# The place of the layernorm's four products in VectorE's step

### Which function is being tuned?

```python
def attn_layer(x, Wqkv, qs, ksc, Wo):
    qkv = x @ Wqkv
    ...
    q = l2norm(q) * qs
    k = l2norm(k) * ksc
    ...                                     # rotary on q and k
    out = local_attention(q, k, v)          # windows of 32, 16 heads of 64
    ...
    return out @ Wo

def ffn_layer(x, g, bln, W1, b1, W2, b2):
    mu = x.mean(-1, keepdims=True)
    var = ((x - mu) ** 2).mean(-1, keepdims=True)
    xn = (x - mu) / jnp.sqrt(var + 1e-05) * g + bln
    hg = xn @ W1 + b1
    a, gate = jnp.split(hg, 2, -1)
    return a * jax.nn.gelu(gate, approximate=False) @ W2 + b2

for i in range(DEPTH):                      # DEPTH = 6
    x = attn_layer(shift_tokens(x), ...) + x
    x = ffn_layer(shift_tokens(x), ...) + x
```

### What was edited?

VectorE's four layernorm products, with their two waits, move within the step: they stood ahead of the mixed product, and now they stand last, behind the gelu products of chunks 0 and 1. No operation is added or taken away, and the other engines' programs are as they were.

```diff
                     if p2:
                         cosine(p2, K, k_normed, k_cos)
-                    if pair(m3):
-                        dve.wait_ge(rstd_done, m3.M + 1)
-                        if m3.l is not 0 or m3.at > 1:
-                            dve.wait_ge(xnt_psum, m3.M)
-                        for s in range(BATCH):
-                            for half, src in enumerate((xb[:, s, m3.j + 1, 0:64], small_ps[:, s * 64:(s + 1) * 64])):
-                                dve.tensor_scalar(xn[:, s, half * 64:(half + 1) * 64], src, mean_var[:, s, 0:1], rstd[:, s:s + 1],
-                                                  ALU.subtract, ALU.mult).then_inc(xn_done, 1)
                     if t:
...
                     if pair(m5):
                         for i in range(2):
                             hidden(m5, i, 3 * m5.M + i + 2)
+                    if pair(m3):
+                        dve.wait_ge(rstd_done, m3.M + 1)
+                        if m3.l is not 0 or m3.at > 1:
+                            dve.wait_ge(xnt_psum, m3.M)
+                        for s in range(BATCH):
+                            for half, src in enumerate((xb[:, s, m3.j + 1, 0:64], small_ps[:, s * 64:(s + 1) * 64])):
+                                dve.tensor_scalar(xn[:, s, half * 64:(half + 1) * 64], src, mean_var[:, s, 0:1], rstd[:, s:s + 1],
+                                                  ALU.subtract, ALU.mult).then_inc(xn_done, 1)
 
                 looped(dve, step, -3)
```

### What does the profiler show before the change?

The page is one execution under the profiler, slowest core; times in us unless marked ns, Lnnn a source line. Parts: engine busy times, 40 slices in busy tenths (PEclk is TensorE's granted clock), DMA queues, the critical chain, the costliest instruction groups (busy, mean ns, idle before and its releaser), DMA issues. The chain is left out here.

```text
span 2106.8 us, 52514 instructions
## 1 busy us (share of the span) xinstructions
PE 1869.6 (89%) x20373; PEld 1362.4 (65%) x20373; DVE 1665.7 (79%) x2496; ACT 1372.5 (65%) x2231; POOL 1209.0 (57%) x996
## 2 busy tenths in 40 slices
PE   4166689999999999998999998999998999999994
PEld 2144456767776677676777776777776677767774
DVE  7986578888886888887888886888886888878874
ACT  3043367777775777776777776777776777767763
POOL 2224376666665666665666665666665666656641
PEclk7598899999999999999999999999999999999998
DMA  0002022223222223222223222223223232222220
GB/s 26 11 0 83 1 59 70 62 54 80 72 70 55 64 57 90 65 60 65 59 58 85 71 53 64 60 62 82 72 50 71 55 79 72 71 55 60 57 61 21
DMA packets 95219, 124.23 MB, mean 59 GB/s; under 512 B 28012, under 2 KB 42288, under 8 KB 95024
## 3 DMA queue, kind: packets, MB, share of 16 engines
q1 hardware_dynamic: 95024, 121.55, 22.9%
HBM read 20.03 MB, written 1.05 MB: 10 GB/s over the span
## 5 line engine op out<-in xcount | busy, mean ns | idle before, releaser
L1409 POOL TENSOR_TENSOR local_roped<-local_roped,local_turned 128x1024 f32<-128x1024 f32 x192 | 453.9, 2364 | 167.2 <-DVE local_roped L1466 152.1
L1402 POOL TENSOR_TENSOR local_turned<-local_normed,local_tables 128x512 f32<-128x512 f32 x384 | 500.4, 1324 | 0.1
L1400 POOL TENSOR_TENSOR local_hold_p<-all_zero 128x1 f32<-128x1 f32 x192 | 117.5, 612 | 491.1 <-DVE local_normed L1460 485.6
L1454 DVE TENSOR_REDUCE local_sums<-local_squares 128x16 f32<-128x1024 f32 x192 | 233.3, 1215 | 191.8 <-ACT local_squares L1295 191.8
L1089 PE MATMUL psum<-front_wqkv,local_xs_t 128*128 128x512 f32 x768 | 370.8, 606 | 1.5 <-DVE local_probs L1508 0.8
L1098 PE MATMUL psum<-front_wqkv,local_xs_t 128*128 128x512 f32 x384 | 204.0, 613 | 64.3 <-DVE local_hid_t L1471 44.1
L1333 ACT COPY front_k_t<-psum 64x1024 f32<-64x1024 f32 x192 | 193.0, 1005 | 92.9 <-PE psum L1102 91.8
L1466 DVE TENSOR_TENSOR local_roped<-local_normed,local_tables 128x1024 f32<-128x1024 f32 x192 | 238.4, 1242 | 12.4 <-DVE local_normed L1460 4.2
L1460 DVE TENSOR_TENSOR local_normed<-psum,local_rnorm 128x1024 f32<-128x1024 f32 x192 | 231.2, 1204 | 11.4 <-ACT local_rnorm L1302 11.0
L1295 ACT ACTIVATE local_squares<-psum 128x1024 f32<-128x1024 f32 x192 | 196.4, 1023 | 52.3 <-PE psum L1089 49.9
L1370 ACT COPY local_q_t<-psum 128x1024 f32<-128x1024 f32 x96 | 97.2, 1013 | 193.5 <-PE psum L1102 193.5
(11 more groups left out here) (207 smaller groups left out, 3224.7 us busy)
## 6 DMA issues: line engine op xcount, KB each, us to landing
front_v_span<-local_v_rows SPq DMA_DIRECT2D x576, 128.0 KB, 2.4
front_v_span<-local_v_rows SPq DMA_DIRECT2D x380, 64.0 KB, 2.0
front_wqkv<-in_L_ffn_Wqkv SPq DMA_DIRECT2D x18, 512.0 KB, 3.7
front_wo<-in_L_ffn_Wo SPq DMA_DIRECT2D x6, 512.0 KB, 4.8
front_w<-in_L_ffn_W SPq DMA_DIRECT2D x6, 341.0 KB
rwkv_xin<-in_L_attn_x SPq DMA_DIRECT2D x2, 512.0 KB, 4.0
all_rotary<-in_rotary SPq DMA_DIRECT2D x1, 1024.0 KB, 6.7
out<-final_y SPq DMA_DIRECT2D x2, 512.0 KB, 3.2
```

Of the source, the lines that this page charges most:

```text
L1402: pool.tensor_tensor(heads(turned[:])[:, :, half:half + HALF], heads(normed[:, which, t.s, :])[:, :, HALF - half:HEAD_DIM - half], tab[:, ...
L1409: pool.tensor_tensor(roped[:, which, t.s, :], roped[:, which, t.s, :], turned[:], ALU.add).then_inc(roped_done, 1)
L1454: dve.tensor_reduce(sums[:, which, t.s, :], heads(squares[:, which, :]), AX.X, ALU.add).then_inc(summed, 1)
```

### How long did it take before?

| what | number |
|---|---|
| median of 3 timed runs | 2108.18 us (2106.82 to 2112.9) |
| profiled execution, its own time | 2108.58 us |
| its span | 2106.8 us |
| TensorE busy (PE) | 1869.6 us, 89% |
| VectorE busy (DVE) | 1665.7 us, 79% |
| ScalarE busy (ACT) | 1372.5 us, 65% |
| GpSimd busy (POOL) | 1209.0 us, 57% |
| mean granted TensorE clock | 0.96 |
| layernorm products from PSUM, L1517 | 96 of 334 ns |
| layernorm products from SBUF, L1517 | 96, shortest 301, median 311, longest 2158, mean 1171 ns |
| reduction of squares, L1454 | 192 of 1215 ns |
| floor of the sums, L1456 | 192 of 237 ns (0.17 us in the step shown) |
| gelu products, L1471 | 144 of 475 ns |

### Did it help?

The edit cost 2.0% of the run time.

The change makes the kernel slower: 2152.36 us, median of 4 runs (2149.07 to 2157.63), against 2108.94 us before (median of 4 runs, 2106.82 to 2112.9). The ratio is 1.0204, with a 95% interval of 1.0189 to 1.0219; by the medians 43.4 us were lost. The span of the profiled executions went from 2106.8 to 2150.8 us, 44.0 us longer.

The account below looks back on a forecast made before the run. TensorE was taken to bound the kernel; the projection starting 0.85 us later per border, net of the vanished 1.0 us wait, makes 37 us over 44 borders: 2145 us, range 2131 to 2158, chance of slower 0.87.

Parts of the forecast that it names:

- The wait of 1.0 us at the first half of the values vanishes: At each border TensorE's wait for chunk 2's gelu product, 44 times, 44.1 us in total, was to vanish.
- One product is held up by GpSimd's addition, and isn't at the new place: One SBUF-to-SBUF layernorm product lasts 2.15 us beside GpSimd's addition, its like 0.31; moved last, it meets an idle GpSimd.
- The projection starts 0.85 us later at each border, net of the vanished wait: The output projection, waiting for all four products, starts near 1043.4 us, not 1042.57; over 44 borders 37 us.
- Only 44 borders count; those with other waits change little: The loss was summed over 44 borders; borders at the layers' ends, with other waits, should change little.
- TensorE's busy time was put at nothing: The forecast's sum had only the later projection starts, 37 us, and no term for TensorE's busy time.
- Nothing behind the projection takes the delay back: Between borders TensorE is busy 32.27 of 32.30 us, so no slack there takes back the 0.85 us.
- The other side: VectorE's freed 1.7 us per border bring its chains forward; only the vanished 44.1 us count: 2064 us; chance of faster 0.07.

### Why was the prediction right, and where it missed?

The main cause of the loss: TensorE's output projection writes the PSUM bank from which VectorE reads for the four layernorm products, so it waits for all four. Moved to the end of VectorE's step, they stand behind the reduction of Q's squares and two gelu products, and the projection waits 85.5 us for them in 47 places, where it waited 1.6 us before the change. The wait that the move removed, at the first half of the values, was 44.1 us, so TensorE's waits grew by 39.8 us net, of the 44.0 us by which the profiled execution became longer. With VectorE's order left as changed and only this wait lifted, by an early copy of what the products read, the kernel took 2053.62 us in place of 2152.36.

- *The wait of 1.0 us at the first half of the values vanishes.* Right. It was 44.1 us in 44 places, and the trace after has none of it. Its worth shows once nothing takes its place: with the products right behind the gelu product of chunk 2, ahead of the reduction, the kernel took 2057.87 us, 52.0 us less than before.
- *One product is held up by GpSimd's addition, and isn't at the new place.* Right in both traces. Before, 45 of the 96 products from SBUF took 2.14 to 2.16 us, each begun about 0.25 us after GpSimd's addition and ended 0.04 to 0.06 us behind it; after, the longest took 308 ns. The Trainium skill, "SBUF — State Buffer", section "SBUF: two separate sides", says that GpSimd and those VectorE instructions that run in a two-port mode or have two SBUF inputs share one pair of SBUF ports under an exclusive lock, which whoever starts first holds for its whole instruction. The trace agrees: at 1037.38 us a product that reads PSUM started together with the addition and took 0.34 us, and the next one, from SBUF to SBUF, took 2.15. No row shows the mode in which a product ran.
- *The projection starts 0.85 us later at each border, net of the vanished wait.* The mechanism is right, the size is a little high. Most of the new waits are 1.74 us (42 of the 47 lie between 1.72 and 1.75), most of the old ones 0.96 to 1.07. Over the 44 borders that had the old wait, the new ones add up to 77.2 us and the old to 44.1: 0.75 us each. From the end of ScalarE's squares to the start of the projection 3.5 us had been summed; the rows of the kernel after show 3.27 (1054.10 to 1057.37). The durations had been added end to end, while in the rows an operation of VectorE can start before the one ahead has ended: the gelu products 0.07 us before the end of the floor, the layernorm products 0.09 us before the end of the gelu products. The range for 0.5 to 1.15 us over 44 borders is 2130 to 2159 us and not 2131 to 2158; this changes nothing.
- *Only 44 borders count; those with other waits change little.* This step failed at both ends of the local stage. At its first border the projection's wait grew from 1.08 to 2.67 us, and at the last two, where TensorE has no values to make between the hidden layer's products and the projection, from 0.50 us in all to 3.23 and 2.42 us. These three add 6.7 us. The 33.1 us of the 44 borders and these 6.7 make the 39.8 us of idle time that came on; with 44 times 0.85, 37 us had been summed for all, so that the two errors nearly cancel by luck.
- *TensorE's busy time was put at nothing, without a reason.* It rose by 3.4 us, and the last two borders show where time was lost:

```profile
2090.97 3.78 PE L1144 MATMUL psum<-front_wo,local_o_t 128*128 128x128 f32 x16 [3.23 <-DVE local_xn L1529]
...
2110.26 3.49 PE L1144 MATMUL psum<-front_wo,local_o_t 128*128 128x128 f32 x16 [2.42 <-DVE local_xn L1529]
```

Behind these two stops the projection took 3.78 and 3.49 us, where it takes 2.05 behind a stop at a granted clock of 1.00: 3.2 us more. The granted clock was 0.50 from 2090.9 to 2096.5 us, the lower of TensorE's two levels (1.2 GHz), and 0.56 on the mean from 2110.2 to 2113.8; before the change the projection's group at the last of these borders took 2.05 us at a clock of 1.00. The measured 2152.36 us is 7 us above the 2145 that was named: about 2.8 us of it are waits, 3.4 busy time, and 0.8 the median before, which was 2108.18 us when the prediction was made and is 2108.94 with the fourth run.

- *Nothing behind the projection takes the delay back.* Right: in a window of 30.40 us between two borders TensorE was busy for 30.39 us, before and after.
- *The other side, that VectorE's freed 1.7 us would bring everything forward, to 2064 us.* It didn't come about, since VectorE does its work in order and the freed time went ahead of products that were themselves moved further back. It was to be had in another order: what pays is that the mixed product and chunk 2's gelu product come first, not that the layernorm's products come last.

How the 85.5 us of waits are made up: with the two gelu products (0.87 us) put behind the layernorm's, the wait summed to 48.8 us and the kernel took 2111.95 us, 0.17% more than before; with the reduction and the floor put behind them too, the wait was 5.3 us. So the gelu products ahead of the layernorm's make a little less than half of it (36.7 of 85.5 us). The reduction with its floor makes the rest but for 5.3 us, together with VectorE's own wait for ScalarE's squares ahead of the reduction (0.45 us ahead of 1054.13 us in the kernel after).

### What carries over to other kernels?

When an operation is moved back in an in-order engine, look up who waits for it on the engine that bounds the kernel: here that was a projection that needed only the PSUM bank, not the result. Moved to the first place at which it was hardly held up any more, the operation gave 2057.87 us; moved to the last place in the step, 2152.36. And where a wait is only for a buffer to come free, a copy that frees it early (0.28 us here) can be worth as much as a good place for the operation itself: with it, the last place gave 2053.62 us.

### What did the runs show of the hardware?

A stop of TensorE cost more than its idle time. From the start of the hidden layer's products to the start of the keys' turning, a border without a stop took 4.37 us in both kernels that had no wait there, the one with the products right behind chunk 2's gelu product and the one with the early copy. It took 5.68 us before (1038.68 to 1044.36) with 1.04 us idle, and 6.38 us after the change (1052.88 to 1059.26) with 1.74 us idle. Both are 0.27 us more than the idle time explains. In the rows, a matmul group that follows without a stop starts 0.16 to 0.17 us before the end of the one ahead of it, by the modelled ends, and the group behind a stop lasts 0.10 us longer (2.05 us against 1.95 for the projection). Over 44 borders 0.27 us are 12 us. The two faster kernels gained 7.9 us (with 3.7 us more of waits at the projection than before) and 12.1 us beyond the 44.1 us of the lifted wait, and TensorE's busy time in them is 13.8 and 10.6 us below the 1869.6 us before. Before and after the change have one such stop each at the 44 borders, so it cancels between them.

After some long stops TensorE's granted clock was at its lower level, and not after all of equal length. In the kernel after, a stop of 3.23 us was followed by a clock of 0.50 and one of 2.42 us by 0.56, both near the end of the local stage; one of 2.67 us at the stage's start was followed by 1.00. At the last border but one, stops of 2.45 us were followed by 0.55 with the products behind the reduction, and by 1.00 with them behind chunk 2's gelu product. Each is from one execution.

The hold-up between VectorE and GpSimd was seen both ways. In the timeline of the kernel after:

```profile
1040.93 1.23 DVE L1466 TENSOR_TENSOR local_roped<-local_normed,local_tables 128x1024 f32<-128x1024 f32 x1 [0.23 <-DVE local_normed L1460]
1041.02 3.51 POOL L1402 TENSOR_TENSOR local_turned<-local_normed,local_tables 128x512 f32<-128x512 f32 x2
...
1047.34 2.50 POOL L1402 TENSOR_TENSOR local_turned<-local_normed,local_tables 128x512 f32<-128x512 f32 x2
```

Where VectorE's product of two SBUF tensors had started 0.09 us earlier, GpSimd's two products took 3.51 us in place of 2.50; VectorE's own kept its 1.23 us. Not every operation on SBUF is held up: VectorE's reduction of SBUF data, begun at 1042.89 us while GpSimd's two products were still running (to 1044.53), took its usual 1.22 us.
